# V weighed in bursts of two steps, with three buffers of probabilities

## What was changed

The weighings of two consecutive steps are done together, in every even slot, behind its score tiles; the last burst of a batch entry moves into the first slot of the next. `prob` gets a third buffer, and the semaphore's starting count goes from 2 to 3. In slots with a burst the list of max tiles ahead of it is one longer. V is kept 17 wide for each head (16 and the ones) where it was padded with zeros to 32; the rows of `u` that are no longer written are zeroed once at the start. The estimate of TensorE's work in a slot, by which max tiles are spread over slots, counts the burst where it now is.

```diff
+    VD = DK + 1
+    NB = 3
...
-        attention = GH * (width + diagonal * P) + 4 * width
+        burst = 0 if slot % 2 else sum(4 * (NQ - max(k - q * QB, 0) * P) for q, k in
+                                       (steps[(slot - 2) % NST], steps[(slot - 1) % NST]))
+        attention = GH * (width + diagonal * P) + burst
...
-        return max(min(tensor, 8000) - vector, 500)
+        return max(min(tensor, 10000) - vector, 500)
...
-        return maxima[0:1], maxima[1:2], maxima[2:n], tasks, maxima[n:]
+        early = 1 if slot % 2 else 2
+        return maxima[0:1], maxima[1:1 + early], maxima[1 + early:n], tasks, maxima[n:]
...
-        vs = sb("vs", [P, T, H, VC])
+        vs = sb("vs", [P, T, H, VD])
...
-        prob = sb("prob", [P, 2, GH, NQ])
+        prob = sb("prob", [P, NB, GH, NQ])
...
-                act.wait_ge(s["probs_used"], b * NSL + last + 1 + 2)
+                act.wait_ge(s["probs_used"], b * NSL + last + 1 + NB)
...
-                        nc.scalar.activation(prob[:, n % 2, 2 * pair:2 * pair + 2, q0:NQ],
+                        nc.scalar.activation(prob[:, step % NB, 2 * pair:2 * pair + 2, q0:NQ],
...
-                    elif n == 0 and g > 0:
-                        u_out(b, g - 1, QH - 1)
-                u_out(b, G - 1, QH - 1)
+                    elif n == 0 and b * G + g > 0:
+                        u_out(*divmod(b * G + g - 1, G), QH - 1)
...
+            nc.vector.memset(u[:], 0.0).then_inc(s["dve_const"], 1)
...
-            pe.sem_inc(s["probs_used"], 2)
+            pe.sem_inc(s["probs_used"], NB)
...
-                    last = mm(u[j * VC:(j + 1) * VC, q0:NQ], vs[:, kb, g * GH + j, :], prob[:, n % 2, j, q0:NQ],
+                    last = mm(u[j * VC:j * VC + VD, q0:NQ], vs[:, kb, g * GH + j, :], prob[:, step % NB, j, q0:NQ],
                               start=(kb == 0), stop=(kb == (qh + 1) * QB - 1), skip_group_check=True)
...
                     for m in m1:
                         max_tile(b, *m)
-                    if slot > 0:
-                        weigh(b, slot - 1)
+                    if slot % 2 == 0 and b * NSL + slot > 0:
+
+                        weigh(b * NSL + slot - 2)
+                        weigh(b * NSL + slot - 1)
                     for m in m2:
                         max_tile(b, *m)
...
-                weigh(b, NSL - 1)
...
+            weigh(B * NSL - 2)
+            weigh(B * NSL - 1)
```

More of the change, by code:

```diff
@@ L445, in load_stacks @@
                 if not isinstance(a, int) or a > 0:
-                    sp.wait_ge(s["probs_used"], a * NSL - (NSL - (g + 1) * NST) + 2)
+                    sp.wait_ge(s["probs_used"], a * NSL - (NSL - (g + 1) * NST) + NB)
                 for w in range(2):
@@ L572, in _ @@
                                     pattern=[[1, P]], channel_multiplier=-1).then_inc(s["pool_const"], 1)
-            nc.gpsimd.memset(vs[:, :, :, DK:VC], 0.0).then_inc(s["zeroed"], 1)
-            pool.wait_ge(s["zeroed"], 3)
-            nc.gpsimd.memset(vs[:, :, :, DK:DK + 1], 1.0).then_inc(s["pool_const"], 1)
+            nc.gpsimd.memset(vs[:, :, :, DK:VD], 1.0).then_inc(s["pool_const"], 1)
             def rstd_of(n, batch):
@@ L610, in iteration @@
                     add_bias(b - 1)
+            pool.wait_ge(s["pool_const"], 7)
             rstd_of(0, 0)
@@ L723, in _ @@
             each_batch(iteration)
+            u_out(B - 1, G - 1, QH - 1)
             for slot in range(NSL):
@@ L981, in _ @@
             pe.wait_ge(s["mods_done"], 1)
-            pe.wait_ge(s["dve_const"], 3)
+            pe.wait_ge(s["dve_const"], 4)
             pe.wait_ge(s["loaded_w"], 16 * 9)
@@ L1097, in score_tile, with weigh @@
                 last.then_inc(s["scores"], 1)
-            def weigh(b, slot):
+            def weigh(step):
+                b, slot = divmod(step, NSL)
                 g, n = divmod(slot, NST)
```

## What the kernel has to compute

```python
h = _layernorm(x) * (1 + ca) + sa
c_q, c_kv = h @ W_dq, h @ W_dkv
Q, K, V = c_q @ W_uq, c_kv @ W_uk, c_kv @ W_uv      # 16 heads of 16
scores = einsum('bqhd,bkhd->bhqk', Q, K) / sqrt(16)
scores = where(causal, scores, -inf)
attn = softmax(scores)
x = x + ga * (einsum('bhqk,bkhd->bqhd', attn, V).reshape(...) @ W_o)
h = _layernorm(x) * (1 + cb) + sb
x = x + gb * ((h @ W1.T + b1) @ W2.T + b2)
```

## Baseline

| | |
|---|---|
| median of three runs | 1432.26 us |
| the profiled execution | 1433.82 us, span 1432.0 us |
| TensorE busy | 1312.6 us, 92% of the span |
| VectorE busy | 1019.6 us, 71% |
| ScalarE busy | 824.7 us, 58% |
| chain that ended last | TensorE 69%, VectorE 16%, ScalarE 6%, issue 4%, DMA 3% |
| weighing, line 1110 | 3072 matmuls, 328.7 us busy |
| exponentials, line 703 | 768, mean 811 ns |
| maximum of 128x512, line 811 | 512, mean 685 ns |
| masked maximum, line 807 | 1024, mean 513 ns |

### Profiler output for the unedited kernel

One profiled execution on the slowest core, in us unless ns is written; L12 is line 12 of the kernel. 1 busy time (PEld: TensorE's weight loads), 2 busy tenths in 40 slices (PEclk: granted clock), 3 DMA queues, 4 the chain that ended last, 5 costly groups with the idle time before them and its releaser, 6 DMA issues.

```text
span 1432.0 us, 24943 instructions
## 1 busy us (share of the span) xinstructions
PE 1312.6 (92%) x8744; PEld 642.3 (45%) x8744; DVE 1019.6 (71%) x3156; ACT 824.7 (58%) x1234; POOL 335.0 (23%) x307
## 2 busy tenths in 40 slices
PE   3589989999999999999999999999999999999946
PEld 2224334444554445444554435544454445544525
DVE  4588768777778778867777767877687778778302
ACT  2217656566547575566557575566666575556721
POOL 5300330125101350026201350015301260010112
PEclk9759989999999999999999999999999999999977
DMA  3772186607762185616763086614765086421240
GB/s 90 132 148 47 48 162 125 114 31 126 153 141 87 49 161 123 145 31 118 139 150 101 31 162 138 128 48 91 140 144 117 18 166 144 108 60 17 84 80 30
DMA packets 99469, 147.75 MB, mean 103 GB/s; under 512 B 17608, under 2 KB 53896, under 8 KB 99344
## 3 DMA queue, kind: packets, MB, share of 16 engines
q1 hardware_dynamic: 99344, 146.15, 47.6%
HBM read 102.31 MB, written 34.62 MB: 96 GB/s over the span
## 4 chain that ended last, share of the span: by engine, by line
PE 69%; DVE 16%; ACT 6%; issue 4%; DMA 3%; POOL 1%; SPq 1%; ACTq 0%; DVEq 0%; POOLq 0%
PE u L1110 15%; PE sm L1077 15%; PE st L1094 12%; DVE sm L807 6%; PE sm L1019 4%; PE sm L1055 4%; PE sm L1040 4%; PE sm L1060 3%; PE st L1092 3%; DVE mx L811 3%; PE sm L1016 2%; ACT xn L680 2%; ACT prob L703 2%; PE sm L1012 2%; PE sm L1023 2%
## 5 line engine op out<-in xcount | busy, mean ns | idle before, releaser
L703 ACT ACTIVATE prob<-st 128x1024 f32<-128x1024 f32 (+3 forms) x768 | 584.8, 811 | 336.6 <-PE st L1094 333.4
L807 DVE CUSTOM_DVE_ANT_0 sm<-sm,mask_qk 128x128 f32<-128x128 f32 (+3 forms) x1024 | 480.7, 513 | 171.5 <-PE sm L1077 166.7
L1077 PE MATMUL sm<-ks,qs 96*128 96x512 bf16 (+3 forms) x1536 | 451.9, 338 | 32.3 <-DMA ks<-parts_scratch 13.2
L1094 PE MATMUL st<-qs,ks 99*128 99x512 bf16 (+3 forms) x1536 | 408.4, 328 | 1.8 <-ACT prob L703 1.1
L811 DVE TENSOR_REDUCE mx<-sm 128x1 f32<-128x512 f32 x512 | 333.4, 685 | 55.2 <-PE sm L1077 52.7
L1110 PE MATMUL u<-prob,vs 128*32 128x512 f32 (+3 forms) x3072 | 328.7, 501 | 8.7 <-ACT us L691 8.3
L1077 PEld LDWEIGHTS sm<-ks,qs 96*128 96x128 bf16 x1536 | 139.7, 98 | 301.0 <-issue 86.8
L1092 PE MATMUL st<-mask_kq,ident_b 128*128 128x128 bf16 x1024 | 205.6, 221 | 14.0 <-DMA qs<-mrow 8.4
L1094 PEld LDWEIGHTS st<-qs,ks 99*128 99x128 bf16 x1536 | 148.4, 99 | 121.2 <-ACT prob L703 20.2
L580 POOL TENSOR_TENSOR rstd<-var,half 128x8 f32<-128x8 f32 x16 | 26.3, 1643 | 618.8 <-DVE var L792 618.8
L807 DVE DVE_READ_ACCUMULATOR2_ANT mx<- 128x1 f32 x1024 | 142.4, 139 | 0.1
(11 more groups left out here) (124 smaller groups left out, 1040.8 us busy)
## 6 DMA issues: line engine op xcount, KB each, us to landing
parts_scratch<-parts SPq DMA_DIRECT2D x32, 768.0 KB, 6.5
qs<-parts_scratch SPq DMA_DIRECT2D x192, 128.0 KB, 4.7
ks<-parts_scratch SPq DMA_DIRECT2D x192, 128.0 KB, 7.2
w<-L_ffn_W_dram SPq DMA_DIRECT2D x16, 1024.0 KB, 5.4
xa<-L_attn_x_dram SPq DMA_DIRECT2D x8, 1024.0 KB, 5.7
uc<-us SPq DMA_DIRECT2D x128, 64.0 KB, 2.4
w<-L_attn_x_dram SPq DMA_DIRECT2D x8, 1024.0 KB, 6.2
w<-inv_scratch SPq DMA_DIRECT2D x16, 512.0 KB
```

The costliest lines, as they stand in the source:

```text
L703: nc.scalar.activation(prob[:, n % 2, 2 * pair:2 * pair + 2, q0:NQ], st[:, pair, :, q0:NQ], ACT.Exp, scale=SCALE).then_inc(s["exped"], 1)
L807: last = nc.vector.tensor_tensor_reduce(out=scores, in0=scores, in1=mask_qk[:, NQ - w:NQ], scale=1.0, scalar=LOWEST, op0=ALU.add, op1=ALU. ...
L1077: last = mm(bank[:, j * w:(j + 1) * w], qs[0:ROWS, h, qb * P:(qb + 1) * P], ks[0:ROWS, h, k0:k0 + w], start=True, stop=True)
L1094: last = mm(st[:, pair, j, q0:NQ], ks[:, h, kb * P:(kb + 1) * P], qs[:, h, qh * NQ + q0:(qh + 1) * NQ], start=not diagonal, stop=True, ski ...
```

## On the chip

Run time went up by 4.4%.

The kernel takes 1495.43 us (1494.09 to 1498.41, four runs) where the kernel before took 1433.11 us (1431.39 to 1434.20, four runs): 62 us slower, a ratio of 1.0439 with a 95% interval of 1.0419 to 1.0459.

A forecast was written before the change was run, and what follows sets the result against it. TensorE was taken to bound the kernel. 184 new bursts at 0.22 us give 40 us; a quarter let go leaves 30, and the batch-end pause makes about 32 us in all: 1400 us, range 1380 to 1425.

The forecast's parts named there:

- The allowance for waiting: Over the whole kernel: waits on VectorE and ScalarE take a quarter of the 40 us saving, leaving 30 us.
- A burst saves one entry and one exit: TensorE at the V weighings: 0.14 us of fixed cost plus some 0.08 us of gap per burst, 184 new bursts, 40 us.
- TensorE bounds the kernel: From 270 to 1260 us: TensorE busy 963 of 990 us at clock 0.99, VectorE 751 us.
- The third buffer keeps the exponentials free of the burst: ScalarE's exponentials writing `prob`: the third buffer keeps them free of the burst; no separate size given.
- The other side: Max tiles ahead of bursts: the third waits 0.35 us for VectorE in 192 slots, 67 us against 40, 1460 us; slower 0.09.
- The pause at the end of a batch entry goes: End of each batch entry, where two weighings followed each other directly before: the pause goes, worth a few us.

## Afterwards

### Why the prediction was wrong

Forecast were 1400 us (1380 to 1425) and a gain; measured were 1495 us against 1433, 62 us slower. The step that failed is the allowance for waiting: a quarter of the saving, ten us, was let go because TensorE was taken to bound the kernel. The traces showed 93 us of added time, nearly all of it waiting, in the six middle ones of the eight batch entries, against 41 us saved there.

The main cause: while two steps' products with V run back to back, up to 1.84 us, TensorE makes neither scores for ScalarE nor max tiles for VectorE. They have two pairs of score banks and three max banks to live on and run dry: at the start of one such burst ScalarE had 0.90 us of work left and VectorE 1.41 us, and they then stood idle for 2.11 and 1.93 us. TensorE waits for them when it comes back with more than they can take. One weighing in every slot had been the filler that gave both engines time. This is shown by cutting their work: with bursts as the only difference in order the kernel took 1462.4 us against 1432.0 us with single weighings; with half the exponentials left out, 1442.3 against 1420.5; with half the exponentials and half the maxima left out, 1392.2 against 1399.5. A loss of 30 us becomes a gain of 7 once both consumers have slack. In this order of cuts ScalarE accounts for 30.4 - 21.9 = 8.5 us of the turn and VectorE for 21.9 + 7.4 = 29 us. Of the other order only the bursts were run: halving the maxima alone took 44 us off them, halving the exponentials alone 20 us. Not shown are two things. With both cuts the bursts still lose 35 us to waits in the six middle entries that single weighings do not (65 us without cuts); that this remainder is starvation too is argued from the waits, not from a run. And no run gave the consumers more banks, so that shallow buffers are the reason is read from the timeline.

The 62 us in parts: bursts alone 30 us (1462.4 against 1432.5), the third max tile ahead of the burst 21 us (1483.4), the new spread of max tiles over slots 12 us (1495.4). The 17-wide V, the third buffer and the moved end of the batch entry alone took 1432.0 us and cost nothing.

Point by point:

- *A burst saves one entry and one exit, 0.22 us, 40 us in all.* Right: the gap ahead of a weighing is 0.10 us and the fixed cost inside and behind it 0.14 us (medians from start to start), and a burst pays them once for two. Six of the eight batch entries have 138 new bursts, about 32 us. From start to start 41 us were saved there: 7 us more because a weighing no longer waited for the eviction of its bank, and about 3 us through the narrower V. The Trainium skill, "TensorEngine Tiling (Array Packing)", Key Properties, says that a change of the tiling mode drains TensorE; the traces agree in so far as a weighing in four column groups has this fixed cost of about 0.10 and 0.14 us, once for a group of 8 matmuls and once for a group of 16.
- *TensorE bounds the kernel, 963 of 990 us busy, so a quarter of the saving may be lost.* This step failed. The modelled ends of matmuls count short waits as busy: a 512-column matmul is shown 0.38 us long while the next one starts 0.22 us after it, so a wait of up to 0.16 us behind it does not show. In the six middle entries the streamed columns made 834.5 of 981.9 us, 85%, while TensorE showed 97% busy from 270 to 1260 us. The Trainium skill, "Perfetto Trace Analysis", Identifying the Most-Contended Engine, says that the matmul busy share is not a good measure of how close a kernel is to its limit, because matmuls are pipelined; the two shares here agree with it. TensorE, ScalarE and VectorE were running in step, with slots of 3.55 and 3.27 us (even and odd). The bursts alone made them 4.35 and 2.63 us, and the kernel after 4.54 and 2.64. The time that is neither streaming nor the fixed cost of a weighing grew from 69 to 162 us where a loss of ten was allowed for; the part of it that ends with ScalarE or VectorE grew from 39 to 130 us. More than twice the saving went, not a quarter.
- *The third buffer keeps the exponentials free of the burst.* Nothing contradicts it, and it is beside the point. ScalarE does not lack a place to write to, it lacks scores to read: of its 345.3 us of idle time before exponentials in the kernel after, 342.3 us end with the scores (333.4 of 336.6 us in the kernel before). The next scores stand behind the burst in TensorE's order.
- *The other side: the third max tile ahead of each burst waits for VectorE, 0.35 us in 192 slots, 1460 us in all.* The mechanism was there, with 21 us or 0.11 us a slot instead of 67: in six entries, max tiles in even slots waited 37.1 us for VectorE with the third tile ahead and 19.0 us with two. The 192 slots were too many: only 22 of the 24 even slots of a batch entry get a third tile there, and 19 with the old spread. It was not needed for a slower kernel: with two max tiles ahead the time was already 1462 us.
- *The pause at the end of a batch entry goes, a few us.* The wait of a weighing for the eviction of its bank went from 8.3 us to none with the bursts. The moved end gave no time by itself: with only that, the 17-wide V and the third buffer this wait was still 8.3 us, and the kernel took as long as before (ratio 0.9998).

### What to carry to other kernels

Work on the busiest engine that feeds nobody is useful as filler between pieces that feed others: before lumping it together to save fixed costs, compare the length of the lump with the work that the consumers still have in their buffers when it starts, 1.84 us here against 0.90 us on ScalarE and 1.41 us on VectorE. A wait in the trace names only the consumer that came last; cut its work in an experiment and see whether the time comes back or the wait moves to the next one. Here, with half the exponentials left out, the wait for them fell from 19.7 to 6.2 us and the longest wait for VectorE rose from 10.5 to 21.6 us. And a fixed cost that can be read exactly, and is really saved, may still be worth nothing where the engines run in step.

### What the runs showed of the hardware

The fixed cost of a column-grouped weighing does not depend on how many columns it streams (128 to 512 for each head) or on whether one or two follow each other: 0.131 to 0.137 us inside and behind it (medians) with V 17 wide. With V 32 wide it was 0.145 us; the narrower V saves 4.7 us of busy time (328.7 to 324.0 us) and no measurable time of the kernel. The gaps did not lower the granted clock: it was 1.00, the level of 2.4 GHz, from 270 to 1260 us in the slower kernel.
